# Staging ring, chunk schedule, statistics order and eviction engine in the attention half of an attention and FFN layer

**Profile.** How to read it: one execution, slowest core, us unless ns; L and a number is a source line. 1 busy time by engine, 2 the same in 40 slices (tenths; PEclk the granted TensorE clock), 3 DMA queues, 4 the chain that set the end, 5 groups by cost and what they waited for, 6 DMA issues and landing times.

```text
span 2675.2 us, 34098 instructions; the slowest of 8 cores (2655.7 to 2675.2 us)
## 1 busy us (share of the span) xinstructions
PE 2371.5 (89%) x10756; PEld 1278.1 (48%) x10756; DVE 1544.2 (58%) x2321; ACT 1262.8 (47%) x1163; POOL 560.3 (21%) x1225
## 2 busy tenths in 40 slices
PE   4878666678784999999999999999999999999995
PEld 3656444566663344444444444444444444444442
DVE  3354445667675665656656566565656656565641
ACT  5545333332422654555545555554555545455540
POOL 2121111222211122222222222222222222222110
PEclk9888778899897999999999999999999999999998
DMA  7645555536353534434344453444434344454421
GB/s 246 196 157 191 169 170 177 182 119 205 119 175 111 107 99 108 110 94 114 96 114 103 103 115 88 117 99 112 106 103 112 89 118 99 107 111 94 98 61 40
DMA packets 401251, 329.99 MB, mean 123 GB/s; under 512 B 341424, under 2 KB 341552, under 8 KB 401072
## 3 DMA queue, kind: packets, MB, share of 16 engines
q1 hardware_dynamic: 354560, 159.42, 26.5%
q0 software_dynamic: 46080, 167.79, 18.8%
q10 hardware_dynamic: 432, 0.60, 0.1%
HBM read 176.76 MB, written 67.11 MB: 91 GB/s over the span
## 4 chain that ended last, share of the span: by engine, by line
PE 75%; DMA 8%; issue 6%; DVE 4%; ACT 3%; POOL 3%; SPq 0%; DVEq 0%; ACTq 0%; POOLq 0%
PE psf L540 33%; PE psh L524 33%; PE psa L470 5%; PE psu L489 3%; DMA aoscr<-ao 3%; DMA wst<-w1T 2%; PE pst L459 2%; DMA wst<-w2T 2%; ACT gu L801 1%; DMA xr<-x 1%; POOL ve L269 1%; DVE bn L561 1%; DVE bn L562 1%; POOL rstd L273 1%; DVE w1q L592 0%
## 5 line engine op out<-in xcount | busy, mean ns | idle before, releaser
L524 PE MATMUL psh<-w1q,qdT 128*128 128x512 fp8e4 x4096 | 899.1, 380 | 37.9 <-DMA qdT<-qd 37.0
L540 PE MATMUL psf<-w2q,qhT 128*128 128x512 fp8e4 x4096 | 898.0, 380 | 11.4 <-ACT t L887 11.4
L524 PEld LDWEIGHTS psh<-w1q,qdT 128*128 128x128 bf16 x4096 | 401.5, 98 | 525.5 <-issue 45.3
L540 PEld LDWEIGHTS psf<-w2q,qhT 128*128 128x128 bf16 x4096 | 401.6, 98 | 497.7 <-issue 17.1
L871 ACT ACTIVATE hb<-psh,zerov,g 128x1024 f32<-128x1024 f32 x256 | 308.4, 1205 | 653.7 <-PE psh L524 653.7
L696 DVE TENSOR_REDUCE mxh<-hb 128x1 f32<-128x1024 f32 x256 | 310.5, 1213 | 213.8 <-ACT hb L871 213.6
L489 PE MATMUL psu<-lnT,winTr 128*128 128x512 f32 x1024 | 279.1, 432 | 144.8 <-ACT gu L801 142.7
L489 PEld LDWEIGHTS psu<-lnT,winTr 128*128 128x128 f32 x1024 | 212.1, 212 | 209.3 <-issue 162.7
L879 ACT ACTIVATE y<-hb,magic,a 128x2048 f16<-128x2048 f32 x128 | 261.1, 2087 | 78.5 <-DVE a L708 75.2
L470 PE MATMUL psa<-woutTr,yT 128*128 128x512 f32 x1024 | 256.6, 407 | 2.6 <-DVE yT L575 2.6
L727 DVE BATCH_NORM_STATS2 bnf<-psf 128x6 f32<-128x512 f32 x64 | 44.7, 699 | 358.2 <-PE psf L540 358.2
(11 more groups left out here) (75 smaller groups left out, 1900.4 us busy)
## 6 DMA issues: line engine op xcount, KB each, us to landing
xr<-x POOLq DMA_DIRECT2D x64, 512.0 KB, 5.9
wst<-w1T SPq DMA_DIRECT2D x64, 512.0 KB, 6.5
aoscr<-ao POOLq DMA_DIRECT2D x64, 512.0 KB, 6.2
wst<-w2T SPq DMA_DIRECT2D x64, 512.0 KB, 5.3
xb<-x POOLq DMA_DIRECT2D x64, 512.0 KB, 4.1
ab<-aoscr POOLq DMA_DIRECT2D x64, 512.0 KB, 4.8
y<-t POOLq DMA_DIRECT2D x64, 512.0 KB, 4.4
wi_stg<-winT SPq DMA_DIRECT2D x8, 512.0 KB, 17.2
```

What stands on the lines that cost most here:

```text
L524: mm = t.matmul(psh[q % 3][:, 512 * hf:512 * (hf + 1)], qdT3[ta % 2][:, j, :], w1q3[:, j, 1024 * c + 512 * hf:1024 * c + 512 * (hf + 1)], ...
L540: mm = t.matmul(psf[:, 512 * hf:512 * (hf + 1)], qhT3[ta % 2][:, i, :], w2q3[:, i, 512 * hf:512 * (hf + 1)], start=(i == 0), stop=(i == HT ...
```

**Old kernel.**

| | us |
|---|---|
| median of 3 runs (lowest, highest) | 2681.88 (2679.49, 2686.21) |
| profiled execution, its own time | 2676.78 |
| its span on the slowest core, core 3 | 2675.2 |
| TensorE busy over the span | 2371.5 |
| VectorE busy | 1544.2 |
| ScalarE busy | 1262.8 |
| last W_out matmul of attention ends at | 831.06 |
| first FFN matmul starts at | 862.25 |

**Reference program.**

```python
def ln(x): return (x - x.mean(-1)) / sqrt(x.var(-1) + 1e-5)

def attn(x):                       # D = 1024, L = 2048
    gu = gamma * (einsum('bld,ed->ble', x, W_in) + b_in)
    h_t = exp(lambda_log) * h_(t-1) + gu_t        # scan along the sequence
    return einsum('bld,ed->ble', h, W_out) + b_out + x

def bitlinear(x, w):               # rounded activations, ternary weights
    sx = 127 / max(|x|, axis=-1);  s = mean(|w|)
    return einsum(clip(round(x * sx), -128, 127) / sx, clip(round(w / s), -1, 1) * s)

def ffn(x): return bitlinear(gelu(bitlinear(x, w1)), w2)   # 1024 -> 4096 -> 1024

x = x + ln(attn(ln(x)))
x = x + ln(ffn(ln(x)))
```

**Patch.** The staging ring of the absolute sums and of w1's conversion becomes eight buffers stg in the space that w2q takes later (they hold W_out's chunks first); w2's conversion keeps the three buffers wst with a stream of its own and starts when all else has left the ring. The chunks are spread differently over the tiles, and the threshold of w2 moves to block 11. LN1's statistics of the first two tiles of a block are made half a block earlier than before, at the end of VectorE's work for a block, those of the other two between the next block's scans. The eviction of psa goes from VectorE to ScalarE, without the bias, which VectorE adds in the FFN's residual step. The order of ScalarE's work in a block is new. The loads and the first steps of FFN tiles 0 and 1 stand between the steps of the last block.

```diff
+    ABS2, TERN1, TERN2 = (16, 44), (18, 44), (44, 63)
+
+    def spread(c, span):
+        return span[0] + (c * (span[1] - span[0])) // NCH
+
     def abs_chunks(t):
-        return range(2 * t, 2 * t + 2) if 2 * t < 2 * NCH else range(0)
-
-    def tern_tile(q):
-        return (20 if q < NCH else 41) + (21 * (q % NCH)) // NCH
+        return [c for c in range(2 * NCH)
+                if (c // 2 if c < NCH else spread(c - NCH, ABS2)) == t]
 
     def tern_chunks(t):
-        return [q for q in range(2 * NCH) if tern_tile(q) == t]
-
-
+        return [q for q in range(2 * NCH)
+                if spread(q % NCH, TERN1 if q < NCH else TERN2) == t]
+
+
+
+    NS1, NS2 = 8, 3
     loads = []
-    for t in range(NT):
+    for t in range(TERN2[0]):
         loads += [("abs", a) for a in abs_chunks(t)]
         loads += [("tern", q) for q in tern_chunks(t)]
     load_no = {what: n for n, what in enumerate(loads)}
-    SUMB = (4, 9)
+    SUMB = (4, 11)
...
-            wo_stg = sb("wo_stg", [128, DT * D], F32, st)
+            stg = [sb(f"stg{i}", [128, 1024], F32, st) for i in range(NS1)]
...
-            for b in range(NBLK):
-                if b + 1 < NBLK:
-                    for t in range(TPB):
-                        stats1(TPB * (b + 1) + t)
-                for t in range(TPB):
-                    if b + 2 < NBLK and t == 0:
-                        load_x(TPB * (b + 2))
-                        load_x(TPB * (b + 2) + 1)
-                        load_x(TPB * (b + 2) + 2)
-                    if b + 2 < NBLK and t == 1:
-                        load_x(TPB * (b + 2) + 3)
-                    store_ao(TPB * b + t)
+            stats1(TPB)
+            stats1(TPB + 1)
+            for b in range(NBLK - 1):
+                n1 = TPB * (b + 1)
+                n2 = TPB * (b + 2)
+                stats1(n1 + 2)
+                stats1(n1 + 3)
+                if b + 2 < NBLK:
+                    load_x(n2)
+                    load_x(n2 + 1)
+                    load_x(n2 + 2)
+                store_ao(TPB * b)
+                if b + 2 < NBLK:
+                    load_x(n2 + 3)
+                store_ao(TPB * b + 1)
+                if b + 2 < NBLK:
+                    stats1(n2)
+                store_ao(TPB * b + 2)
+                if b + 2 < NBLK:
+                    stats1(n2 + 1)
+                store_ao(TPB * b + 3)
...
-            g.wait_ge(ao_st[0], 16 * (NT // 2))
-            g.wait_ge(ao_st[1], 16 * (NT // 2))
+
             load_xa(0)
+            stats2(0)
             load_xa(1)
-            stats2(0)
+            store_ao(NT - 4)
             stats3(0)
+            store_ao(NT - 3)
             load_xa(2)
             stats2(1)
+            store_ao(NT - 2)
             stats3(1)
+            store_ao(NT - 1)
...
-                s.dma_start(wo_stg[:, 1024 * k:1024 * (k + 1)],
-                            wout_d[:, 1024 * k:1024 * (k + 1)]).then_inc(wo_ld[k], 16)
+                s.dma_start(stg[k][:], wout_d[:, 1024 * k:1024 * (k + 1)]
+                            ).then_inc(wo_ld[k], 16)
             for n, (what, c) in enumerate(loads):
-                if n >= 3:
-                    before, c0 = loads[n - 3]
-                    if before == "abs":
-                        s.wait_ge(s_abs, c0 + 1)
-                    else:
-                        s.wait_ge(s_tern, c0 + 1)
+                if n < NS1:
+                    s.wait_ge(s_woc, n + 1)
+                elif loads[n - NS1][0] == "abs":
+                    s.wait_ge(s_abs, loads[n - NS1][1] + 1)
+                else:
+                    s.wait_ge(s_tern, loads[n - NS1][1] + 1)
                 src = w1_d if c < NCH else w2_d
                 cc = c % NCH
-                s.dma_start(wst[n % 3][:], src[:, 1024 * cc:1024 * (cc + 1)]
-                            ).then_inc(wst_ld[n % 3], 16)
+                s.dma_start(stg[n % NS1][:], src[:, 1024 * cc:1024 * (cc + 1)]
+                            ).then_inc(stg_ld[n % NS1], 16)
+            for c in range(NCH):
+                if c >= NS2:
+                    s.wait_ge(s_tern, NCH + c - NS2 + 1)
+                s.dma_start(wst[c % NS2][:], w2_d[:, 1024 * c:1024 * (c + 1)]
+                            ).then_inc(wst_ld[c % NS2], 16)
...
-            def attn_out(t):
-                v.wait_ge(s_a, t + 1)
-                if t >= 2:
-                    v.wait_ge(ao_st[t % 2], 16 * (t // 2))
-                v.tensor_tensor(ao[t % 2][:], psa[t % 2][:], bout[:],
-                                op=ALU.add).then_inc(s_ao)
...
-            v.wait_ge(bout_ld, 16)
-            for b in range(NBLK):
+            stats1(TPB)
+            stats1(TPB + 1)
+            for b in range(NBLK - 1):
+                n1 = TPB * (b + 1)
+                n2 = TPB * (b + 2)
...
-                for k in range(DT):
-                    if b + 1 < NBLK and k < TPB:
-                        stats1(TPB * (b + 1) + k)
+                scan(b, 0)
+                scan(b, 1)
+                stats1(n1 + 2)
+                scan(b, 2)
+                scan(b, 3)
+                stats1(n1 + 3)
+                for k in range(4, DT):
                     scan(b, k)
...
                 for tt in range(TPB):
-                    ta = TPB * b + tt
-                    attn_out(ta)
-                    for q in tern_chunks(ta):
+                    for q in tern_chunks(TPB * b + tt):
                         if q == 0:
                             v.wait_ge(s_wic, DT)
                         if q == NCH:
-                            v.wait_ge(s_woc, DT)
+                            v.wait_ge(s_abs, 2 * NCH)
+                            v.wait_ge(s_tern, NCH)
                         ternary(q)
+                if b + 2 < NBLK:
+                    stats1(n2)
+                    stats1(n2 + 1)
...
             def residual(t):
                 i = t % 2
                 o = 12 * i
+                v.wait_ge(ab_ld[i], 16 * (t // 2 + 1))
+                v.tensor_tensor(ab[i][:], ab[i][:], bout[:], op=ALU.add).then_inc(s_ab)
+                v.wait_ge(s_ab, t + 1)
                 v.wait_ge(s_l1b, t + 1)
-                v.wait_ge(ab_ld[i], 16 * (t // 2 + 1))
                 v.tensor_tensor(ab[i][:], ab[i][:], lb[i][:], op=ALU.add).then_inc(s_at)
                 v.wait_ge(s_at, t + 1)
                 v.bn_stats(bn2[:, o:o + 6], ab[i][:, 0:512])
...
+            v.wait_ge(bout_ld, 16)
             v.wait_ge(s_cst, 1)
+            scan(NBLK - 1, 0)
+            scan(NBLK - 1, 1)
+            scan(NBLK - 1, 2)
             residual(0)
+            for k in range(3, DT):
+                scan(NBLK - 1, k)
             r2_of(0)
+            for tt in range(TPB):
+                for q in tern_chunks(NT - TPB + tt):
+                    ternary(q)
+            scale3(0)
             residual(1)
-            scale3(0)
             quant3(0)
             r2_of(1)
...
             def abs_sum(c):
                 n = load_no["abs", c]
-                a.wait_ge(wst_ld[n % 3], 16 * (n // 3 + 1))
-                a.activation(wst[n % 3][:], wst[n % 3][:], AF.Abs, bias=zerov[:], scale=1.0,
-                             accum_out=racc[:, c:c + 1]).then_inc(s_abs)
+                a.wait_ge(stg_ld[n % NS1], 16 * (n // NS1 + 1))
+                a.activation(stg[n % NS1][:], stg[n % NS1][:], AF.Abs, bias=zerov[:],
+                             scale=1.0, accum_out=racc[:, c:c + 1]).then_inc(s_abs)
+
+            def attn_out(t):
+                a.wait_ge(s_a, t + 1)
+                if t >= 2:
+                    a.wait_ge(ao_st[t % 2], 16 * (t // 2))
+                a.activation(ao[t % 2][:], psa[t % 2][:], AF.Identity, bias=zerov[:],
+                             scale=1.0).then_inc(s_ao)
 
             def w_out_copy(k):
                 a.wait_ge(wo_ld[k], 16)
                 a.activation(woutT[:, 1024 * k:1024 * (k + 1)],
-                             wo_stg[:, 1024 * k:1024 * (k + 1)],
-                             AF.Identity, bias=zerov[:], scale=1.0).then_inc(s_woc)
+                             stg[k][:], AF.Identity, bias=zerov[:], scale=1.0).then_inc(s_woc)
 
             for t in range(TPB):
                 ln1(t)
                 evac(t)
             a.wait_ge(s_gb, 1)
-            for b in range(NBLK):
+            for b in range(NBLK - 1):
+                n1 = TPB * (b + 1)
                 ch = [c for tt in range(TPB) for c in abs_chunks(TPB * b + tt)]
-                for k in range(DT):
-                    gamma_u(b, k)
-                    if b == 0:
+                half = len(ch) // 2
+                gamma_u(b, 0)
+                gamma_u(b, 1)
+                ln1(n1)
+                gamma_u(b, 2)
+                ln1(n1 + 1)
+                gamma_u(b, 3)
+                gamma_u(b, 4)
+                if b == 0:
+                    for k in range(DT):
                         w_out_copy(k)
-                    if b + 1 < NBLK and k < TPB:
-                        ln1(TPB * (b + 1) + k)
```

(110 more changed lines are left out.)

**Estimate beforehand.** The prediction took TensorE's waits on ScalarE and VectorE to hold attention, and TensorE to bound the FFN. From 2682 us it took 135 for attention and 33 for the FFN's entry: 2514, stated as 2510 us, range 2455 to 2575.

**Outcome.** Run time went down by 4.9%.

The changed kernel takes 2553.36 us (median of 4 runs, 2538.33 to 2558.46) against 2681.78 us (median of 4): a ratio of 0.951 with a 95% interval of 0.9466 to 0.9554. The profiled execution took 2549.77 us, with a span of 2548.0 us on core 5.

The account below looks back on a forecast made before the run.

Parts of the forecast that it names:

- The mechanism: Attention: eight buffers fetch almost a block ahead and the eviction leaves VectorE, removing TensorE's 142.7 us of waits; 135 us earlier.
- the 41 us a block: Attention after the first 70 us: every block at about the good rate, so 2442 matmuls take 626 us.
- some 32 us a block: ScalarE in attention: 64 evictions add 5 us a block, yet its work stays near 32 us, under the block's length.
- the 696 forecast: End of attention: 70 us plus 626 us, near 696 us instead of 831, 135 us earlier.
- The entry of the FFN: Start of the FFN: loads, layer norms and tile 0's quantization run under block 15; 38 us idle falls to 5, 33 gained.
- the forecast gain of 168 us: Whole kernel: 135 us from attention and 33 us from the FFN's entry, taken off 2682 us.
- The FFN's extra addition: FFN proper: one more VectorE addition a tile, about 1.22 us, costs nothing because TensorE bounds that stage.
- The counter-case: Attention: ScalarE's fixed order holds every block at 67.5 us, 1100 us, about 2915 in all; slower by over 0.3%: 0.03.

**Why the prediction was right, and where 43 us are missing.**

**The main cause.** Before the change a loop of waits held three of the 16 blocks of attention, blocks 5 to 7, at 66 us each. Sums of absolute values on ScalarE waited for weight chunks; the loads of these stood, in the ring's one order, behind loads for buffers that ternary conversions on VectorE had still to free (SyncE, which issues them, stood 105.7 us of these 197 in such waits); the conversions stood behind evictions of the W_out result, W_out behind transposes, and these behind ScalarE. The change opens that loop in two places, by the chunk schedule with the larger ring, and by taking the eviction off VectorE. With all three undone, and all else changed, these blocks took 63.3 us each again, against 45.3 after the change (of the 54 us in all, 18 are TensorE's own busy time, 126.8 us at a mean granted clock of 0.72 against 108.5 at 0.89; what lowers the clock was not tested), and the kernel 0.9815 of its time before, against 0.951. So 0.0305 x 2682 = 82 of the 128 us hang on eviction, schedule and ring (66 to 97 by that run's interval alone; that of the changed kernel adds some 12 us either way, and the spans of the two profiled executions differ by 67 us).

The parts do not add up. With the eviction moved, but schedule and ring as before, attention ended 14 us later than after the change; with schedule and ring changed, but the eviction on VectorE, 13 us later; with all three undone, 64 us later. Nor are they alike. In blocks 5 to 7, 135.8 us after the change, schedule and ring open the loop by themselves (128.7 us with the eviction on VectorE); the eviction's move with the old schedule and a ring of three opens it by half (162.4 us, against 189.9 with all three undone). What the eviction's move adds lies in the later blocks: 356.4 us with it undone, 336.1 after. Undoing the schedule or the ring singly, or the early statistics, changed nothing clear of the spread of the runs. And the eviction moved alone, in the kernel before, left the time at 0.987.

The rest, some 50 us by the ratios and 60 by the spans: against the kernel before, the kernel with these three undone was 18 us shorter in blocks 1 to 4, 7 in blocks 5 to 7, some 20 in blocks 8 to 14 (304.8 for 325.3 us) and 12 at the entry. What gives these is open but for the entry: with the eviction on VectorE, undoing the early statistics as well cost 8 us by the ratios, with intervals that overlap; ScalarE's new order and w2's own stream were not tried apart.

**The mechanism was named, but as a sum of two gains.** The prediction said that VectorE's wait for chunks held the eviction and the scans, and that ring and moved eviction remove it. The runs bear this out, with ScalarE's sums as the loop's other half. That the parts partly stand in for each other it did not say.

**The step that failed is the 41 us a block.** The prediction took it from the rate of one window, 550 to 620 us, where the sums are over: 40.3 us. That is not the rate of a block. The window holds two blocks' worth of W_out matmuls and transposes (128 and 64), but only 86 of W_in's matmuls, 64 a block, before which TensorE waits. In the same trace blocks 8 to 14, all without sums, took 325.3 / 7 = 46.5 us each. So that blocks 1 to 14 came down to 42.6 us each after the change, near 41, is in part luck: the change also took 32 us from blocks 8 to 14, which the prediction had running at 40.3 already.

What kept them above 41 was a wait. The prediction found ScalarE's work, some 32 us a block, short enough to carry the eviction. It counted busy time and left out what an engine that works in order also inherits: the eviction's own wait. Each output buffer ao must have been stored before it is written again; VectorE had stood 63.5 us in that wait; on ScalarE it grew to 130.5 us, with gu, the scaling that empties W_in's result psu for TensorE, behind it. Busy time was not the limit: in blocks 5 to 7 ScalarE was busy 74.2 us, under 25 us a block. The timeline of the kernel after shows one case:

```profile
294.38 0.54 POOL L292 DMA_DIRECT2D aoscr<-ao  x1
...
304.30 1.12 ACT L857 ACTIVATE ao<-psa,zerov 128x1024 f32<-128x1024 f32 x1 [9.45 <-DMA aoscr<-ao]
...
311.69 1.12 ACT L857 ACTIVATE ao<-psa,zerov 128x1024 f32<-128x1024 f32 x1 [6.28 <-DMA aoscr<-ao]
312.71 1.45 ACT L844 ACTIVATE gu<-psu,gbv,vecst 128x512 f32<-128x512 f32 x2
...
313.63 12.55 PE L511 MATMUL psu<-lnT,winTr 128*128 128x512 f32 x48 [9.41 <-ACT gu L844]
```

The store issued at 294.38 lands only 17.2 us later. The DMA issues of 285 to 312 us (size of each, median us to landing) show its company, nine chunk loads into freed staging buffers, which took about as long (with a ring of three instead of eight, and all else as changed, no store took more than 10.1 us):

```profile
stg<-w1T SPq DMA_DIRECT2D x5, 512.0 KB, 13.7
stg<-w2T SPq DMA_DIRECT2D x4, 512.0 KB, 13.8
xr<-x POOLq DMA_DIRECT2D x3, 512.0 KB, 12.4
aoscr<-ao POOLq DMA_DIRECT2D x3, 512.0 KB, 14.4
```

ScalarE stands idle for 9.45 and then 6.28 us before two evictions, and TensorE 9.41 us for the next gu. So attention ended at 728.6 us instead of the 696 forecast, 33 us late. With four output buffers instead of two, and all else as changed, ScalarE's wait for stores fell to 35.8 us, blocks 1 to 14 took 40.0 us each, attention ended at 689.2 us and the kernel took 2509.4 us: that is the missing term, measured. The Trainium skill, DMA: Bandwidth & Descriptors, section SWDGE vs HWDGE vs iDMA, says that the queues of GpSimd and of the other issuers feed the same 16 engines, which take turns between them; the trace agrees so far, with GpSimd's stores landing after 3.0 us at best and after 17.2 us beside SyncE's loads.

**The entry of the FFN gave half of its forecast.** Expected were 33 us: 38 us of idle time less 5. The wait before the first FFN matmul fell by 22.9 us, to 8.3, and 1.9 us came behind it, 8 us short. Besides, the FFN steps that now stand between those of block 15 made that block longer, 42.9 us instead of 34.0 (the 8.9 us are part of attention's 728.6 us already), so the entry is worth 22.9 + 1.9 - 8.9 = 15.9 us. In the spans, the 33 us of attention and these 8 are what is missing of the forecast gain of 168 us. The chain of waits of the kernel after (start, length, piece) shows one way in which it did:

```profile
688.28 6.21 DMA xb<-x
...
695.72 0.77 ACT gu L844
...
696.62 10.18 PE psu L511 x32
```

ScalarE's first FFN step stands between two gu and waits for the load of its input xb, which was issued only after block 14's last store; TensorE waited 3.5 us for the second gu. The prediction took what runs under block 15 to be free.

**The FFN's extra addition cost nothing, as forecast:** 1811.1 us from the first FFN matmul to the end, against 1813.0.

**The counter-case did not come:** it had every block held at 67.5 us by sums that wait for loads on ScalarE; the slowest block after block 0 took 47.6. Its kind was right, ScalarE's fixed order with a DMA wait in it, but the wait was for stores and not for loads.

**What to carry to other kernels.**

When work moves to an engine that runs in order, move its waits with it in the sum: count what it waits for (here a store's landing under the heaviest DMA traffic), what stands behind it on the new engine, and how many buffers lie between. Where a stretch is slow because several engines wait in a loop, one opening can give most of the gain, and parts that open it don't add up; undo them together, not only singly, before you credit any of them. And a rate read from a window of one and a half blocks is not the rate of a block: count from the start of one block to the start of another.

**What the runs showed of the hardware.**

The time from issue to landing of a 512 KB store spread from 3.0 to 17.2 us within the changed kernel, median 5.8 us; with a staging ring of three the most was 10.1 us:

```profile
DMA to landing us min/median/max: 3.0/5.8/17.2
```

The longest single wait of ScalarE for a store was 11.0 us with a staging ring of eight and 6.1 us with a ring of three. The Trainium skill, DMA: Bandwidth & Descriptors, section Anatomy of one DMA, gives about 2.0 us plus the bytes over 436 GB/s for one transfer, an estimate of 3.2 us here; the least, 3.0 us, agrees with it, and the median and the most lie above it.
